# Composing part of the low-rank weight chunks from rounded halves, with the weights in a ring

## The edit

Chunks 13 to 31 except every fourth (15 of 32) are composed as three products of fp32r halves: high x high, high x low, low x high. ScalarE rounds the wide and the scaled narrow part to fp32r, and GpSimd subtracts to get what is left, both one slot before TensorE uses them, in buffers of six. The weights stay in a ring of 16 chunks rather than in 32 places, so a load waits until its place has been used; three loads are under way rather than two. GpSimd scales one chunk at a time rather than two, and does it at the head of its loop step. The product low x low is left out.

```diff
@@ -26,8 +26,8 @@
 FI = F // P
 NP, R = 32, 64
 CH = NP * R // P
-PAIR = 2
-PAIRS = 2 * CH // PAIR
+UNDER_WAY = 3
+RING = 16
 WARM = 6
 KK = P // R
 GT = 4
@@ -37,6 +37,10 @@
 FIRST_CHUNKS = 3
+SPLIT = [c for c in range(3 * CH // 4, 2 * CH) if c % 4]
+HALVES = 6
 C_BQKV, C_QM, C_LG, C_BOUT, C_END = 0, 3, 7, 7 + 2 * NP, 7 + 2 * NP + D
@@ -99,7 +103,11 @@
         lsum = sb("lsum", [P, 2])
         linv = sb("linv", [P, 2])
         wcol = sb("wcol", [P, 2 * CH])
-        parts = sb("parts", [P, 2 * CH, D + F])
+        parts = sb("parts", [P, RING, D + F])
+        narh = sb("narh", [P, HALVES, D], F32R)
+        narl = sb("narl", [P, HALVES, D], F32R)
+        widh = sb("widh", [P, HALVES, F], F32R)
+        widl = sb("widl", [P, HALVES, F], F32R)
         w1h = sb("w1h", [P, F], F32R)
         w1l = sb("w1l", [P, F], F32R)
         w2t = sb("w2t", [P, F])
@@ -141,7 +149,7 @@
         late_loaded = sem("late_loaded")
         xT_loaded = [sem(f"xT_loaded{b}") for b in range(B)]
         xr_loaded = [sem(f"xr_loaded{b}") for b in range(B)]
-        chunk_loaded = [sem(f"chunk_loaded{n}") for n in range(PAIR)]
+        chunk_loaded = [sem(f"chunk_loaded{n}") for n in range(UNDER_WAY)]
         stored = [sem(f"stored{n}") for n in range(2)]
         warm_made = sem("warm_made")
@@ -187,7 +195,11 @@
         x1T_copied = sem("x1T_copied")
         x1T_split = sem("x1T_split")
-        composed = sem("composed")
+        wide_high = sem("wide_high")
+        narrow_high = sem("narrow_high")
+        wide_low = sem("wide_low")
+        narrow_low = sem("narrow_low")
+        chunk_done = sem("chunk_done")
         w1_copied = sem("w1_copied")
         w1_split = sem("w1_split")
         w2t_copied = sem("w2t_copied")
@@ -206,6 +218,9 @@
         block = ctx.enter_context(nc.Block())
+        def chunk_in(eng, c):
+            eng.wait_ge(chunk_loaded[c % UNDER_WAY], 16 * (c // UNDER_WAY + 1))
         @block.sync
         def _(sp):
             sp.dma_start(wqkT[:, :, :], w_qk_t.rearrange("d (n m) -> d n m", n=2)).then_inc(wqk_loaded, 16)
@@ -220,9 +235,11 @@
             def load_chunk(c):
-                if c >= PAIR:
-                    sp.wait_ge(chunk_loaded[c % PAIR], 16 * (c // PAIR))
-                sp.dma_start(parts[:, c, :], weights_v[:, c, :]).then_inc(chunk_loaded[c % PAIR], 16)
+                if c >= UNDER_WAY:
+                    chunk_in(sp, c - UNDER_WAY)
+                if c >= RING:
+                    sp.wait_ge(chunk_done, c - RING + 1)
+                sp.dma_start(parts[:, c % RING, :], weights_v[:, c, :]).then_inc(chunk_loaded[c % UNDER_WAY], 16)
             load_xT(1)
             load_chunk(0)
@@ -334,15 +351,24 @@
             def compose(count):
                 for c in range(done_chunks[0], done_chunks[0] + count):
-                    if c % PAIR == 0:
-                        pe.wait_ge(nar_scaled, c // PAIR + 1)
+                    start, stop = c % CH == 0, c % CH == CH - 1
                     if c == CH:
                         pe.wait_ge(w1_split, 1)
-                    mm = pe.matmul(w_ps, parts[:, c, 0:D], parts[:, c, D:], start=(c % CH == 0), stop=(c % CH == CH - 1),
-                                   skip_group_check=True)
-                    if c % CH == CH - 1:
-                        mm.then_inc(composed, 1)
+                    if c in SPLIT:
+                        k = SPLIT.index(c)
+                        n = k % HALVES
+                        pe.wait_ge(wide_low, k + 1)
+                        pe.wait_ge(narrow_low, k + 1)
+                        pe.matmul(w_ps, narh[:, n, :], widh[:, n, :], start=start, stop=False, skip_group_check=True)
+                        pe.matmul(w_ps, narh[:, n, :], widl[:, n, :], start=False, stop=False, skip_group_check=True)
+                        mm = pe.matmul(w_ps, narl[:, n, :], widh[:, n, :], start=False, stop=stop,
+                                       skip_group_check=True)
+                    else:
+                        pe.wait_ge(nar_scaled, c + 1)
+                        mm = pe.matmul(w_ps, parts[:, c % RING, 0:D], parts[:, c % RING, D:], start=start, stop=stop,
+                                       skip_group_check=True)
+                    mm.then_inc(chunk_done, 1)
                 done_chunks[0] += count
             def ff_in(g, i):
@@ -478,6 +504,15 @@
                 p = pr[:, 2 * n:2 * n + 2, :, 0:KW].rearrange("p c m k -> p (c m) k")
                 act.activation(p, p, ACT.Exp).then_inc(exp_done, 1)
+            def round_chunk(k):
+                c, n = SPLIT[k], k % HALVES
+                chunk_in(act, c)
+                if k >= HALVES:
+                    act.wait_ge(chunk_done, SPLIT[k - HALVES] + 1)
+                act.activation(widh[:, n, :], parts[:, c % RING, D:], ACT.Copy).then_inc(wide_high, 1)
+                act.wait_ge(nar_scaled, c + 1)
+                act.activation(narh[:, n, :], parts[:, c % RING, 0:D], ACT.Copy).then_inc(narrow_high, 1)
             def copy_x1T(b):
                 act.wait_ge(x1_turned, b + 1)
                 act.activation(x1h[:, b * S:(b + 1) * S], xt_ps, ACT.Copy).then_inc(x1T_copied, 1)
@@ -498,8 +533,12 @@
             for b in range(-1, B - 1):
                 if b == 3:
-                    act.wait_ge(composed, 1)
+                    act.wait_ge(chunk_done, CH)
                     act.activation(w1h[:, :], w_ps, ACT.Copy).then_inc(w1_copied, 1)
+                halves = [k for k, c in enumerate(SPLIT) if c // 4 == b + 2]
+                for k in halves[0:1]:
+                    round_chunk(k)
                 if b + 2 < B:
                     place_q(b + 2)
                 exponentials(b + 1, 0)
@@ -507,13 +546,17 @@
                     place_k(b + 2)
                 if b >= 2:
                     copy_x1T(b - 2)
+                for k in halves[1:2]:
+                    round_chunk(k)
                 exponentials(b + 1, 1)
+                for k in halves[2:]:
+                    round_chunk(k)
                 if b == -1:
                     act.wait_ge(vx_cleared, 2)
                 place_v(b + 1)
             copy_x1T(B - 3)
-            act.wait_ge(composed, 2)
+            act.wait_ge(chunk_done, 2 * CH)
             act.activation(w2t[:, :], w_ps, ACT.Copy).then_inc(w2t_copied, 1)
             gelu(0, 0)
             act.wait_ge(w2_ready, 1)
@@ -696,13 +739,19 @@
             pool.tensor_copy(band_bf[:, BLOCKS - 1, :], band_f[:, 2, :]).then_inc(masks_made, 1)
             pool.tensor_copy(pick_bf[:, :], pick_f).then_inc(masks_made, 1)
-            def scale_pair(i):
-                cs = slice(i * PAIR, (i + 1) * PAIR)
-                for n in range(PAIR):
-                    pool.wait_ge(chunk_loaded[n], 16 * (i + 1))
-                pool.tensor_tensor(parts[:, cs, 0:D], parts[:, cs, 0:D],
-                                   wcol[:, cs].unsqueeze(2).broadcast_to([P, PAIR, D]),
-                                   ALU.mult).then_inc(nar_scaled, 1)
+            def scale_chunk(c):
+                chunk_in(pool, c)
+                nar = parts[:, c % RING, 0:D]
+                pool.tensor_scalar(nar, nar, wcol[:, c:c + 1], None, ALU.mult).then_inc(nar_scaled, 1)
+            def split_chunk(k):
+                c, n = SPLIT[k], k % HALVES
+                pool.wait_ge(wide_high, k + 1)
+                pool.tensor_tensor(widl[:, n, :], parts[:, c % RING, D:], widh[:, n, :],
+                                   ALU.subtract).then_inc(wide_low, 1)
+                pool.wait_ge(narrow_high, k + 1)
+                pool.tensor_tensor(narl[:, n, :], parts[:, c % RING, 0:D], narh[:, n, :],
+                                   ALU.subtract).then_inc(narrow_low, 1)
             def bias_x(b):
                 pool.wait_ge(xr_loaded[b], 16)
@@ -726,19 +775,25 @@
                                    ALU.mult).then_inc(x1_made, 1)
             pool.wait_ge(wcol_made, 1)
-            scale_pair(0)
-            scale_pair(1)
+            for c in range(4):
+                scale_chunk(c)
             pool.wait_ge(rowb_made, 1)
             bias_x(0)
-            scale_pair(2)
-            scale_pair(3)
+            for c in range(4, 8):
+                scale_chunk(c)
             pool.wait_ge(consts_made, 2)
             for b in range(B):
+                if 4 * b + 8 < 2 * CH:
+                    for c in range(4 * b + 8, 4 * b + 12):
+                        scale_chunk(c)
+                halves = [k for k, c in enumerate(SPLIT) if c // 4 == b + 2]
+                for k in halves[0:1]:
+                    split_chunk(k)
                 if b + 1 < B:
                     bias_x(b + 1)
-                for i in (2 * b + 4, 2 * b + 5):
-                    if i < PAIRS:
-                        scale_pair(i)
+                for k in halves[1:]:
+                    split_chunk(k)
                 if b >= 1:
                     normalise_z(b - 1)
             normalise_z(B - 1)
```

## The computation

```python
def _compose_weight(logits, A, B):
    vals, idx = jax.lax.top_k(logits, TOP_K)      # TOP_K = 32: all of them
    w = jax.nn.softmax(vals / TEMPERATURE)
    return jnp.einsum('k,kir,kro->io', w, A[idx], B[idx])
...
x = L0_attn_input_embeddings                       # 8 x 256 x 128
x = _layernorm(x + _L0_attn_ref(...))
W1 = _compose_weight(fc1_logits, fc1_A, fc1_B)     # 128 x 512 from 32 x (128 x 64) and 32 x (64 x 512)
W2 = _compose_weight(fc2_logits, fc2_A, fc2_B)     # 512 x 128
x = _layernorm(x + gelu(x @ W1) @ W2)
```

## Where the time went without the edit

| | |
|---|---|
| median of three | 126.08 us (125.69 to 126.37) |
| the profiled execution | 126.72 us, its span 124.9 us |
| busy, of the span | TensorE 91%, weight loads 65%, VectorE 68%, ScalarE 49%, GpSimd 33% |
| chain that ended last | TensorE 82%, VectorE 7%, ScalarE 3%, DMA 3% |
| the composing products (L342) | 23% of the chain, two instructions for a chunk |
| starts of the scores of elements 3 to 7 | 37.0, 48.0, 58.2, 68.5, 78.3 us |
| end of the last scores; the chain is then on VectorE until | 80.27; 88.87 us |
| busy in the slot from 58.2 to 68.5 us | TensorE 10.3, VectorE 8.4, ScalarE 6.0, GpSimd 4.0 us |
| GpSimd normalises one element | 66.28 to 68.60 us |

### Its profile

How to read it: one execution, slowest core, us unless ns; L and a number is a source line. 1 busy time by engine, 2 the same in 40 slices (tenths; PEclk the granted TensorE clock), 3 DMA queues, 4 the chain that set the end, 5 groups by cost and what they waited for, 6 DMA issues and landing times.

```text
span 124.9 us, 5572 instructions
## 1 busy us (share of the span) xinstructions
PE 114.0 (91%) x2476; PEld 81.0 (65%) x2476; DVE 85.1 (68%) x197; ACT 60.8 (49%) x118; POOL 40.8 (33%) x78
## 2 busy tenths in 40 slices
PE   6969999999999989999999999999569999999940
PEld 2458485577477648567746764864458987898930
DVE  4427769936994994997699499599651274635471
ACT  3160979356564645945666375235268035333400
POOL 8301414121175145109207504403333603030350
PEclk9996899999999999999999999999999999999996
DMA  3988677776775866365730000000000000203022
GB/s 86 306 282 273 182 217 217 201 223 213 213 215 152 271 220 200 96 197 193 223 102 0 5 5 0 5 5 5 0 5 0 0 5 0 84 0 87 0 84 84
DMA packets 10663, 14.55 MB, mean 116 GB/s; under 512 B 912, under 2 KB 6544, under 8 KB 10640
## 3 DMA queue, kind: packets, MB, share of 16 engines
q1 hardware_dynamic: 10208, 13.84, 36.4%
q10 hardware_dynamic: 432, 0.36, 0.9%
HBM read 13.15 MB, written 1.05 MB: 114 GB/s over the span
## 4 chain that ended last, share of the span: by engine, by line
PE 82%; DVE 7%; ACT 3%; DMA 3%; issue 2%; POOLq 1%; DVEq 0%; POOL 0%; ACTq 0%
PE ps L342 23%; PE ps L294 11%; PE ps L311 9%; PE ps L361 9%; PE ps L263 4%; PE ps L276 4%; PE ps L322 3%; PE ps L264 3%; PE ps L367 3%; PE ps L354 3%; PE ps L355 3%; PE ps L356 3%; DMA xT<-in_x_t 3%; PE ps L332 2%; DVE pT L572 2%
## 5 line engine op out<-in xcount | busy, mean ns | idle before, releaser
L342 PE MATMUL ps<-parts 128*128 128x512 f32 x64 | 34.9, 634 | 0.0
L460 ACT ACTIVATE qx<-ps,bqm,small_sb 128x256 f32<-128x256 f32 x32 | 15.4, 563 | 18.6 <-PE ps L294 11.7
L564 DVE TENSOR_REDUCE top<-ps 128x16 f32<-128x768 f32 x16 | 15.2, 950 | 11.5 <-PE ps L294 11.5
L572 DVE STREAM_TRANSPOSE pT<-pr 128x1024 f32<-128x1024 f32 x16 | 19.5, 1229 | 0.2 <-ACT pr L479 0.2
L703 POOL TENSOR_TENSOR parts<-parts,wcol 128x256 f32<-128x256 f32 x16 | 9.7, 613 | 28.5 <-DMA parts<-in_weights 25.0
L479 ACT ACTIVATE pr<-pr 128x768 f32<-128x768 f32 x16 | 13.5, 845 | 8.4 <-DVE pr L566 8.4
L472 ACT ACTIVATE vx<-ps 32x288 f32<-32x288 f32 x32 | 13.5, 423 | 7.7 <-PE ps L276 7.1
L311 PEld LDWEIGHTS ps<-vx,pT 128*32 128x32 f32 x1024 | 11.9, 111 | 7.8 <-issue 7.7
L566 DVE TENSOR_TENSOR pr<-ps,top 128x768 f32<-128x768 f32 x16 | 15.3, 957 | 0.6
L294 PEld LDWEIGHTS ps<-kx,qx 32*128 32x128 f32 x512 | 15.5, 188 | 0.0
L294 PE MATMUL ps<-kx,qx 32*128 32x48 f32 x512 | 15.3, 267 | 0.0
(11 more groups left out here) (79 smaller groups left out, 147.4 us busy)
## 6 DMA issues: line engine op xcount, KB each, us to landing
parts<-in_weights SPq DMA_DIRECT2D x32, 320.0 KB, 3.7
xr<-in_x SPq DMA_DIRECT2D x8, 128.0 KB, 3.6
xT<-in_x_t SPq DMA_DIRECT2D x7, 128.0 KB, 4.2
out<-yo SPq DMA_DIRECT2D x3, 256.0 KB, 2.3
out<-yo SPq DMA_DIRECT2D x2, 128.0 KB, 1.8
v_masks_sb<-in_v_masks SPq DMA_DIRECT2D x1, 200.0 KB, 3.4
xT<-in_x_t ACTq DMA_DIRECT2D x1, 128.0 KB, 3.2
wqkT<-in_w_qk_t SPq DMA_DIRECT2D x1, 128.0 KB, 3.1
```

The lines of the kernel that those rows point to most:

```text
L342: mm = pe.matmul(w_ps, parts[:, c, 0:D], parts[:, c, D:], start=(c % CH == 0), stop=(c % CH == CH - 1), skip_group_check=True)
L460: act.activation(qx[:, :, u, :], q_ps.rearrange("p (m q) -> p m q", q=QB), ACT.Identity, bias=bqm[:, u:u + 1], scale=qm[:, u:u + 1]).then_ ...
L564: dve.tensor_reduce(t3, s4, AX.X, ALU.max).then_inc(max_found, 1)
L572: dve.transpose(pT[:, b % 2, 2 * n:2 * n + 2, :, :, :].rearrange("p c m w q -> p (c m w q)"), pr[:, 2 * n:2 * n + 2, :, :].rearrange("p c ...
```

## A guess before measuring

TensorE's gapless chain was taken to set the pace up to the last scores, then VectorE. 126.1 - 2.0 (shorter chunks) + 1.1 (late waits) = 125.2 us, range 123.7 to 127.2; faster 0.52, same 0.22, slower 0.26.

## Measured

Run time went up by 4.9%.

The changed kernel is slower: the ratio of its time to that of before is 1.049, with a 95% interval of 1.0395 to 1.0586. That is 131.9 and 132.6 us against 125.7 to 126.4 us.

What follows compares the result with a forecast made beforehand.

Steps and rivals of the forecast that it cites:

- The gain on TensorE: TensorE's chain: a chunk as three products of rounded halves takes 0.9 us against 1.06; twelve chunks count, 2.0 us gained.
- The ring: GpSimd and ScalarE wait for each other, from scaling two chunks round to normalising: 10.1 to 10.7 us with handovers.
- GpSimd fits into a slot: Despite added roundings and subtractions, each engine still fits into a slot, which falls from 10.3 to about 9.8 us.
- The price of a late ring: Some 0.6 us behind per slot over four slots; VectorE's 1.69 us waiting absorbs most; 1.1 us given back at end.
- The way to slower: Turn of 11.2 us or more: TensorE stalls in last slots, VectorE's final stretch over 2 us late; 127.2 us, chance 0.26.

## Looking back

### Why the prediction was wrong

It forecast a small gain (125.2 us from 126.1), and the kernel lost 5% instead.

**The main cause.** A ring of waits between GpSimd and ScalarE became longer than a slot. GpSimd normalises one element, then scales the next chunks; ScalarE's rounding of the narrow part waits for that scaling, and everything ScalarE does for the attention stands behind it; the rounding of the second chunk of a slot releases GpSimd's subtractions for the second and the third, and behind these comes the next normalising. One turn took 11.7 us where TensorE needs 9.8 to 10.3 for a slot, the stretch of one element with four chunks. With nothing changed but the scaling put ahead of the normalising, which takes the normalising out of the ring, the ratio to the kernel before fell from 1.049 to 1.004 (0.996 to 1.012). With the turn shortened by 0.6 us (two chunks scaled in one operation) it fell to 1.026. With the halves made and left unused it stayed at 1.048, and with no halves at all, but the same loads and places, it was 0.995.

**The gain on TensorE: right for a chunk.** A chunk behind small products was to fall from 1.06 to 0.9 us. It takes 0.89 us (0.43 + 0.23 + 0.23), and twelve such chunks are 2.0 us of TensorE's time. That the kernel gets shorter by as much was not shown: the largest gain in a trace was 0.9 us.

**The ring: the mechanism right, its size wrong, and this is the term that failed first.** Such a turn of waits was forecast, at 10.1 to 10.7 us. The trace of after shows where the rest is:

| part of the turn | forecast, us | measured, us |
|---|---|---|
| scaling two chunks | 0.6 | 1.22 |
| narrow rounding | 0.28 | 0.33 |
| ScalarE's old work up to the second exponential, its rounding left out | 4.3 | 4.58 |
| second rounding | 0.88 | 0.73 |
| third wide rounding, till its subtraction begins | 0.60 | 0.91 |
| subtractions | 1.35 | 1.64 |
| normalising | 2.1 to 2.3 | 2.32 |
| turn | 10.1 to 10.7 | 11.73 |

The forecast let the third rounding release the last subtractions. In the trace that rounding is done at 72.56 us and GpSimd begins at 72.85, when it is through with the second chunk: two pairs of subtractions, 3.30 us from 71.19 to 74.49, stand in a row in the turn. The largest part of the error is the scaling, 0.6 us. The time of one operation on 256 elements (613 ns) was halved for 128 elements, but the new operation on 128 elements with one weight for each partition takes 604 ns. The subtractions were forecast at 1.0 and 0.35 us from these 613 ns, which in proportion give 1.23 and 0.31; they measured 1.28 and 0.46. The Trainium skill, page "GPSIMD Engine Reference", section 3.1, gives 4497 ns for a two-input addition of 2048 fp32 elements, by estimate 2.2 ns an element; the trace agrees for the subtractions, (1283 - 459) / (512 - 128) = 2.15 ns for each further element. The 0.55 us that ScalarE waits for the transposed x1 was taken out of the turn as idle time, though it is part of it: the transposes wait for ScalarE's own placing of k.

**GpSimd fits into a slot: wrong.** It was held that each engine still fits into a slot of about 9.8 us. GpSimd's own work in a turn was 10.3 us (11.73 less a wait of 1.43), and with the scaling put ahead of the normalising it worked 10.27 us from one scaling to the next without a wait.

**The price of a late ring: wrong.** It was held that ScalarE falls behind by 0.6 us a slot, that VectorE's waiting takes most of it, and that some 1.1 us are given back at the end. But TensorE's transposes of x1 stand in the middle of each slot, use the bank from which q and k are placed, and wait for the placing of k two elements ahead. So a late ScalarE stops TensorE in the same slot: 1.69, 0.45, 1.96 and 0.54 us, 4.6 in all, and the slots were 12.9, 10.2, 13.1 and 10.2 us. After the two long stalls the granted clock was at its lower level for some 4 us, 2.8 us of slower products. Stalls and slower products, less the 2.0 us of gain, account for the 5.3 us that the trace shows between the scores of elements 2 and 7. The slower clock is hardly a second cause beside the ring: the four slots took 11.63 us in the mean, which is one turn, and with two chunks scaled in one operation, where the clock stayed full, they took 10.90 us, again about one turn (11.0 to 11.2). That a full clock in the changed kernel would only have lengthened the stalls is argued from this and not shown.

**The way to slower** was told with the right condition, a ring of 11.2 us or more, and with the wrong damage: 127.2 us, by late values and a late start of VectorE. The part behind the last scores is the same in both traces (46.8 and 46.7 us); the damage was in the slots.

**Left open.** With the scaling put ahead of the normalising, the trace showed 0.9 us less than before between elements 2 and 7, and a granted clock of 0.83 from 86 to 96 us took it back. With two chunks scaled in one operation as well, a trace showed 0.9 us less again, but the times (126.7 and 128.2 us against 126.0 to 127.4) no gain. How much the shorter products can bring was not settled.

### What to carry to other kernels

Before work is put on engines with room to spare, follow the waits once around: from an engine's new operation through all that stands behind it in order, back to the same engine; if the turn is longer than the slot of the engine that sets the pace, the room is of no use (here GpSimd was busy for 57% of the span and ScalarE for 54%, but GpSimd for 10.3 of the 11.7 us of a turn). The Trainium skill, page "Perfetto Trace Analysis", section "Optimization Strategy", says to find the gaps on the pacing engine and which semaphore each waits for; the trace agrees, as a gap that came back at the same transposes in four slots (0.45 to 1.96 us) led to a placing of k, and that to a scaling on GpSimd. Moving one piece of work ahead of another on the same engine can then be worth more than the saving that the change was made for.

### What the runs showed of the hardware

On GpSimd, multiplying 128 x 128 fp32 by one value for each partition took 604 ns, while multiplying 128 x 256 by two broadcast columns took 613 ns and subtracting 128 x 128 into fp32r 459 ns: half the elements were not half the time. TensorE's clock fell to its lower level after stalls of 1.69 and 1.96 us that were each followed by 1 to 2 us of work; behind the stalls of 0.55, 0.93, 1.33 and 1.32 us of the run with chunks scaled in pairs it stayed full. With the halves made and left unused it stayed full behind stalls of 1.47 and 1.45 us, and behind one of 2.59 us the first two transposes already took 0.69 us rather than 0.41. At the start, three traces with the full clock from 9 to 15 us reach the scores of element 2 at 25.6 to 25.8 us, and three with 0.50 to 0.80 of it in parts of this stretch at 27.1 to 28.8 us; the former scale chunks one by one, the latter in pairs, and the changed kernel, with the same start as the former, got there at 29.5 us, so no cause is shown.
